# Sums, counts, node keys and slot numbers of a graph network's scatter mean, laid out otherwise in PSUM

### What is the reference?

```python
def _srgnn_conv(x, W, b, src, dst, num_nodes):
    xl = x @ W.T + b
    msgs = xl[src]
    agg = segment_sum(msgs, dst, num_segments=num_nodes)
    cnt = segment_sum(ones(src.shape[0]), dst, num_segments=num_nodes)
    return agg / maximum(cnt, 1.0)[:, None]
...
input_in  = _srgnn_conv(hidden, W_in, b_in, src, dst, n)     # 6250 nodes, 256 columns
input_out = _srgnn_conv(hidden, W_out, b_out, dst, src, n)
# GRU gates from [input_in, input_out] and hidden, then the routed experts
```

### Which lines change?

The 512-column product becomes two: the high half and then the low half go into the same 256 columns of one bank. Each ring slot gets 16 more values, the first of which is 1.0, so that the low product has 257 columns and the last one is the count. The mean is then one ScalarE scaling of the sums; VectorE's addition of the two halves is gone, as is its wait for ScalarE. Two banks come free. The node keys move from SBUF to one of them, and a copy of the slot numbers (0, 1, 2, ...) that the second sort compares with to the other. Each visit of a batch ends with one more product of one column, of zeros.

```diff
-        node_key = sb("node_key", [P, 2, P], F32)
+SLOT = 2 * D + 16
-        ring = sb("ring", [P, RING, 2 * D], F16)
+        ring = sb("ring", [P, RING, SLOT], F16)
-        sums, counts = (banks[4], banks[6]), (banks[5], banks[7])
+        sums = (banks[4][:, 0:D + 1], banks[6][:, 0:D + 1])
+        counts = (banks[4][:, D:D + 1], banks[6][:, D:D + 1])
+        node_key = banks[5][:, 0:2 * P].rearrange("p (a m) -> p a m", a=2)
+        iota_bank = banks[7].bitcast(F16)[:, 0:STEPS]
...
-                        out=rings[d][:, i % ring_slots[d], :], out_offset=None, in_=table[:],
+                        out=rings[d][:, i % ring_slots[d], 0:2 * D], out_offset=None, in_=table[:],
...
-            def hi_mean_step(q, k):
+            def mean_step(q, k, dest):
                 act.wait_ge(S["inv_ready"], q)
-                a.activation(hi_mean[:], sums[k][:, 0:D], ACT.Copy, scale=inv_count[:, 1:2]
-                             ).then_inc(S["hi_mean_ready"], 1)
+                a.activation(dest, sums[k][:, 0:D], ACT.Copy, scale=inv_count[:, 2 * k + 1:2 * k + 2]
+                             ).then_inc(S["evac_done"], 1)
...
-                    ins = e.tensor_scalar(slots, iota_cols[:], slot_of[d][:, bass.ds(t, 1)], 2.0,
+                    ins = e.tensor_scalar(slots, iota, slot_of[d][:, bass.ds(t, 1)], 2.0,
                                           ALU.is_le, ALU.mult)
...   # later_groups passes iota_bank as iota, first_groups passes iota_cols
-                v.wait_ge(S["hi_mean_ready"], j + (d * BUCKETS + 1))
-                e.scalar_tensor_tensor(out=dest, in0=sums[k][:, D:2 * D], scalar=inv_count[:, 1:2],
-                                       in1=hi_mean[:], op0=ALU.mult, op1=ALU.add).then_inc(S["evac_done"], 1)
...   # likewise in out_means of the second direction
-                        summed = t.matmul(sums[k][:, :], oh, rows, start=False, stop=False, skip_group_check=True)
-                        ins = t.matmul(counts[k][:, 0:1], oh, ones_col[:], start=False, stop=False,
-                                       skip_group_check=True)
+                        t.matmul(sums[k][:, 0:D], oh, high, start=False, stop=False, skip_group_check=True)
+                        ins = t.matmul(sums[k], oh, low, start=False, stop=False, skip_group_check=True)
                         if q == BATCH - 1 and frees:
-                            summed.then_inc(S["slot_done"], BATCH)
-                    ins.then_inc(S["node_onehot_used"], 1)
+                            ins.then_inc(S["slot_done"], BATCH)
+                    t.matmul(counts[k], zeros16[:, 0:P], ones_col[:], start=False, stop=False,
+                             skip_group_check=True).then_inc(S["node_onehot_used"], 1)
```

More of the change, by code:

```diff
@@ L183, in gnn_moe_program @@
         bucket_key = sb("bucket_key", [P, NB + 1], F32)
-        node_key = sb("node_key", [P, 2, P], F32)
         decode_work = [carve("live", [NS], I32) for _ in range(3)]
-        at["live"] = max(at["live"], LIVE + WIDE_RING * D)
+        at["live"] = max(at["live"], LIVE + WIDE_RING * SLOT // 2)
         gather_row_0 = carve("live", [NS], I32)
         receiver_0 = carve("live", [NS])
-        assert at["live"] - 2 * NS >= LIVE + WIDE_RING * D
+        assert at["live"] - 2 * NS >= LIVE + WIDE_RING * SLOT // 2
         onehot_bucket = carve("live", [2, NS], F16)
@@ L212, in gnn_moe_program @@
         ring_at = -(-nc.sbuf_base // 32) * 32
-        ring = sb("ring", [P, RING, 2 * D], F16)
-        rings = (ring[:], over(region_at + 4 * LIVE, [WIDE_RING, 2 * D], F16))
+        ring = sb("ring", [P, RING, SLOT], F16)
+        rings = (ring[:], over(region_at + 4 * LIVE, [WIDE_RING, SLOT], F16))
         ring_slots = (RING, WIDE_RING)
         inv_count = sb("inv_count", [P, 4], F32)
-        hi_mean = sb("hi_mean", [P, D], F32)
         mean_b = sb("mean_b", [P, D], F32)
@@ L311, in gnn_moe_program @@
                  "decoded  turn owners_marked owners_summed rows_landed slot_done "
-                 "node_onehot_used key_ready node_onehot_ready bucket_done inv_ready hi_mean_ready "
+                 "node_onehot_used key_ready node_onehot_ready bucket_done inv_ready "
                  "inv_step evac_done fold_in fold_zero small_in fold_summed bias_folded fold_done experts_in x_used "
@@ L632, in _, with spill_mean @@
                 first_columns(FIRST_TURNS + s_ * ROW_TURNS, FIRST_TURNS + (s_ + 1) * ROW_TURNS)
-            def spill_mean(j, k):
-                hi_mean_step(j + 1, k)
+            def spill_mean(j, k, spilled=None):
+                act.wait_ge(spill_landed[k], (j // 2 if spilled is None else spilled) * 16 + 16)
+                act.sem_inc(S["turn"], 1)
+                mean_step(j + 1, k, mean_a_t[:, k, :])
                 act.wait_ge(S["evac_done"], j + 3)
@@ L652, in bucket_columns @@
                 later_columns(r, ends[0], ends[1])
-                spill_mean(r * TURN + (SORT_BUCKET + n_ - 1), (n_ + 1) % 2)
+                spill_mean(r * TURN + (SORT_BUCKET + n_ - 1), (n_ + 1) % 2,
+                           r * (TURN // 2) + (SORT_BUCKET + n_ - 1) // 2)
                 later_columns(r, ends[1], ends[2])
@@ L713, in out_mean @@
             def out_mean(r, o):
-                hi_mean_step(r * 2 + (BUCKETS + o + 1), 0)
+                mean_step(r * 2 + (BUCKETS + o + 1), 0, mean_b[:])
             def rz_values(r, o):
@@ L991, in _, with sort_step @@
             slots_and_rows(0)
-            def sort_step(d, t, i, words, slots):
+            def sort_step(d, t, i, words, slots, iota):
                 ins = e.tensor_scalar(words, iota_cols[:, 0:P], row_of[d][:, bass.ds(t, 1)],
@@ L1008, in later_groups @@
                         sort_step(1, r * (sum(BURST) * TURN * GROUP) + (g * GROUP + i), i, row_word[:, buf, :],
-                                  slot_step[:, buf, :])
+                                  slot_step[:, buf, :], iota_bank)
             def decode_rows(d):
@@ L1053, in decode_receivers @@
                 s2 = decode_rooms[d][2]
+                if d == 1:
+                    e.memset(rings[1][:, :, 2 * D:2 * D + 1], 1.0)
                 v.wait_ge(S["owners_summed"], d + 1)
@@ L1060, in decode_receivers, with first_groups @@
                 v.wait_ge(S["decoded"], 2 * d + 2)
-            def first_groups(first, last):
+            def first_groups(first, last, iota):
                 with v.Fori(first, last) as r:
@@ L1068, in first_groups @@
                             k = g_ * GROUP + i
-                            sort_step(0, r * SORT_BUFS + k, i, row_word[:, k, :], slot_step[:, k, :])
-            first_groups(0, FIRST_TURNS)
+                            sort_step(0, r * SORT_BUFS + k, i, row_word[:, k, :], slot_step[:, k, :], iota)
+            first_groups(0, FIRST_TURNS, iota_cols[:])
             row_scales()
+            v.wait_ge(S["fold_done"], 2)
+            step(e.tensor_copy(banks[7][:, 0:STEPS // 2], iota_cols[:].bitcast(F32)))
+            e.memset(ring[:, :, 2 * D:2 * D + 1], 1.0)
             for s_ in range(LN_GROUPS):
-                first_groups(FIRST_TURNS + s_ * ROW_TURNS, FIRST_TURNS + (s_ + 1) * ROW_TURNS)
+                first_groups(FIRST_TURNS + s_ * ROW_TURNS, FIRST_TURNS + (s_ + 1) * ROW_TURNS, iota_cols[:])
                 low_rows(s_)
@@ L1109, in more_onehots, with mean_a @@
                         visit(b)
[L1111 to L1115, removed]
+            def mean_a(j, k):
+                v.wait_ge(S["bucket_done"], j + 1)
+                e.tensor_scalar(has_edge[:, bass.ds(j, 1)], counts[k], 1.0, None, ALU.min)
+                e.tensor_scalar(inv_count[:, 2 * k:2 * k + 1], counts[k], 1.0, LO_SCALE, ALU.max, ALU.mult
                                 ).then_inc(S["inv_step"], 1)
-                v.wait_ge(S["inv_step"], j + (d * BUCKETS + 1))
-                e.reciprocal(inv_count[:, 1:2], inv_count[:, 0:1]).then_inc(S["inv_ready"], 1)
-                v.wait_ge(S["inv_ready"], j + (d * BUCKETS + 1))
-                v.wait_ge(S["hi_mean_ready"], j + (d * BUCKETS + 1))
-                e.scalar_tensor_tensor(out=dest, in0=sums[k][:, D:2 * D], scalar=inv_count[:, 1:2],
-                                       in1=hi_mean[:], op0=ALU.mult, op1=ALU.add).then_inc(S["evac_done"], 1)
[L1125 to L1130, removed]
+                v.wait_ge(S["inv_step"], j + 1)
+                e.reciprocal(inv_count[:, 2 * k + 1:2 * k + 2], inv_count[:, 2 * k:2 * k + 1]).then_inc(S["inv_ready"], 1)
             def rank_bucket(j, before, after):
@@ L1135, in rank_bucket @@
                 if j:
-                    mean_a(j - 1, (j - 1) % 2, (j - 1) // 2)
+                    mean_a(j - 1, (j - 1) % 2)
                 more_onehots(begun)
@@ L1144, in sort_bucket @@
                 later_groups(r, ends[0], ends[1])
-                mean_a(r * TURN + (SORT_BUCKET + n_ - 1), (n_ + 1) % 2, r * (TURN // 2) + (SORT_BUCKET + n_ - 1) // 2)
+                mean_a(r * TURN + (SORT_BUCKET + n_ - 1), (n_ + 1) % 2)
```

(27 more changed lines are left out.)

### What does the profiler show before the change?

One profiled execution on the slowest core, in us unless ns is written; L12 is line 12 of the kernel. 1 busy time (PEld: TensorE's weight loads), 2 busy tenths in 40 slices (PEclk: granted clock), 3 DMA queues, 4 the chain that ended last, 5 costly groups with the idle time before them and its releaser, 6 DMA issues. The chain is left out here.

```text
span 3045.6 us, 60812 instructions
## 1 busy us (share of the span) xinstructions
PE 2501.0 (82%) x14509; PEld 1546.6 (51%) x14510; DVE 1771.6 (58%) x5419; ACT 1213.4 (40%) x1940; POOL 2136.2 (70%) x2101
## 2 busy tenths in 40 slices
PE   5899994667899998988958887888788887599895
PEld 2355552223445454544525555555555555377774
DVE  8877775765555555555635666667576766522221
ACT  6377770005666666666601111111111211044443
POOL 0377776765777777777777777777777777267875
PEclk9999997878999999999968999999899999599998
DMA  5011101335333333333334444444444444135553
GB/s 170 10 35 38 50 18 51 100 88 158 106 107 108 105 106 101 107 107 106 109 112 122 130 130 128 123 126 126 129 129 126 128 124 120 41 62 80 79 79 52
DMA packets 176190, 298.86 MB, mean 98 GB/s; under 512 B 49731, under 2 KB 121412, under 8 KB 176070
## 3 DMA queue, kind: packets, MB, share of 16 engines
q0 software_dynamic: 104512, 234.02, 29.6%
q10 hardware_dynamic: 49718, 41.41, 4.3%
q1 hardware_dynamic: 21840, 22.20, 2.3%
HBM read 255.56 MB, written 41.91 MB: 98 GB/s over the span
## 5 line engine op out<-in xcount | busy, mean ns | idle before, releaser
L441 POOL DMA_INDIRECT ring<-split_rows,live x782 | 784.5, 1003 | 289.1 <-issue 233.2
L441 POOL DMA_INDIRECT over<-split_rows,gather_row x782 | 774.8, 991 | 238.5 <-issue 231.3
L1640 PE MATMUL bank<-over,over 128*128 128x393 f16 x5184 | 897.8, 333 | 15.7 <-ACT over L615 15.7
L1640 PEld LDWEIGHTS bank<-over,over 128*128 128x128 f16 x5184 | 505.3, 99 | 385.0 <-ACT over L615 16.7
L615 ACT ACTIVATE over<-live,live 128x788 f16<-128x788 f16 x588 | 504.0, 938 | 258.4 <-PE bank L1640 175.5
L402 POOL DMA_INDIRECT list<-sort,sort x272 | 283.0, 1040 | 204.7 <-DVE sort L979 114.8
L1716 PE MATMUL bank<-over,dense 128*128 x976 | 290.9, 401 | 159.2 <-SPq L529 87.4
L1716 PE MATMUL bank<-ring,dense 128*128 x976 | 288.3, 403 | 115.0 <-SPq L529 70.3
L1717 PE MATMUL bank<-ones_col,dense 128*128 128x1 f16 x1952 | 331.8, 170 | 0.0
L995 DVE TENSOR_SCALAR over<-iota_cols,live,live 128x128 f32<-128x128 f16 x784 | 233.4, 350 | 139.6 <-PE bank L1640 139.4
L607 ACT ACTIVATE hi_mean<-bank,inv_count 128x256 f32<-128x256 f32 x98 | 46.5, 475 | 580.2 <-DVE inv_count L1118 323.7
(11 more groups left out here) (305 smaller groups left out, 3518.7 us busy)
## 6 DMA issues: line engine op xcount, KB each, us to landing
norm<-in_x SPq DMA_DIRECT2D x20, 640.0 KB
ring<-split_rows,live POOLq DMA_INDIRECT x782
over<-split_rows,gather_row POOLq DMA_INDIRECT x782, 2.7
split_rows<-over SPq DMA_DIRECT2D x10, 640.0 KB, 3.4
dense<-in_x ACTq DMA_DIRECT2D x50, 128.0 KB, 2.2
dense<-in_edge_means ACTq DMA_DIRECT2D x50, 128.0 KB, 2.9
out<-dense ACTq DMA_DIRECT2D x25, 256.0 KB, 2.4
routed_rows<-dense ACTq DMA_DIRECT2D x25, 256.0 KB
```

Source lines behind the costliest of these rows:

```text
L441: g.indirect_dma_start(out=rings[d][:, i % ring_slots[d], :], out_offset=None, in_=table[:], in_offset=bass.IndirectOffsetOnAxis(ap=gather ...
L1640: ins = t.matmul(bank[h][:, 0:HS + 1], rows_(half), slots(h), start=False, stop=False, skip_group_check=True)
```

### How long did it take before?

| what | before |
|---|---|
| time, median of 3 runs | 3040.43 us (3040.27 to 3041.02) |
| the profiled execution's own time, and its span | 3047.64 us, 3045.6 us |
| busy: TensorE, VectorE, ScalarE, GpSimd | 82%, 58%, 40%, 70% |
| first direction's gathers, second direction's gathers | about 509 to 1569 us, 1569 to 2590 us |
| one product of 128x512 and one count column, start to start | 0.24 us (1005.37 to 1005.61 us) |
| one 128x256 gate product, start to start, same columns summed | 0.12 us (1808.15 to 1808.27 us) |
| TensorE's wait for gathered rows, 900 to 1592 us | 56.4 us |
| TensorE's wait for gathered rows, 1592 to 2600 us | 87.1 us |
| second sort's slot comparison on VectorE (L998, 128x788 f16) | 0.427 us, 196 times |
| GpSimd's wait for free slots, 540 to 900 us / 900 to 2600 us | 41.5 us / 13.6 us |

### What did the forecast say?

The prediction took GpSimd's gathers to set the pace from 509 to 2590 us. Gains of 26 + 28 us from freed gathers and 4 us from VectorE's means, 58 us in all, gave 2982 us, range 2955 to 3015.

### What happened to the run time?

Slower: a run takes 1.4% more time than it did.

The changed kernel takes 3083.53 us (median of 4 runs, 3077.19 to 3093.86) against 3040.72 us before: a ratio of 1.0144, 95% interval 1.0113 to 1.0175. It is slower by 43 us; 2982 us were predicted. The profiled execution took 3093.86 us, the longest of the four, with a span of 3092.1 us against 3045.6 us before. TensorE's mean granted clock is 0.926 of full speed against 0.922 before, and 0.92 in both from 1570 to 2600 us, so the clock isn't where the time went.

What follows compares the result with a forecast made beforehand.

Steps and rivals of the forecast that it cites:

- the term for the products: TensorE's sums: two products of 256 and 257 columns take 2 x 0.12 us against 0.24 us, changing the sum under 20 us.
- the gathers' pace: From 509 to 2590 us GpSimd's gathers, 782 per direction issued nearly back to back, set the pace; TensorE waits for rows.
- The step that held: Gathers in both directions: node keys in PSUM remove most hold-up beside VectorE's comparisons, gaining about 26 us and 28 us.
- The strongest way to the slower side: PSUM operands free GpSimd of nothing, slot comparisons' 84 us more reach TensorE: 3068 us; chance of slower 0.08.
- The 4 us forecast from VectorE's lighter means: First buckets, where GpSimd waits for slots: VectorE loses the addition and its wait, about 1.1 us a bucket, gaining 4 us.

### Why was the prediction wrong?

**The cause of the loss** is TensorE's instruction stream. In the traces before and after, the products of the sums with an operand at an address that depends on the loop's counter have register programs (2,440 before, 4,392 after), and those with fixed addresses alone, 1,952 before and 488 after, have none. Splitting the 512-column product gave each tile a second operand of the first kind, and the trace shows 1,952 more register programs, four to each visit, which is one pass over a batch of four tiles (10 in a pass of the loop instead of 6). Two visits shown in the traces start 1.62 us apart before and 2.12 us after. Over all passes that waited for no semaphore, the loop's instructions took 1.56 us before and 2.09 us after (medians), and 4 x 0.124 us of that is the added programs. With both halves of the rows read from a constant tile at a fixed address, and all else of the change kept, a visit took 1.26 us and the kernel 2968.92 us. With three computed addresses put into the old kernel's count columns alone, a visit took 1.81 to 2.03 us and the kernel 3056.08 us.

**The step that failed** is the term for the products: "two products of 256 and 257 columns should take 2 x 0.12 us, as the gate products do, against 0.24 us for the old pair; the sum changes by less than 20 us over 1,952 pairs and lies under the gathers' pace". The price came from products of another kind. The array does take such a pair in 0.22 us where the instruction stream has run ahead of it, but in the loop a pair took 0.28 us, and the idle time ahead of each visit grew from 0.5 to 0.8 us. The gate products, from which the 0.12 us came, have fixed addresses, and the trace before records no register program for the 1,764 of them (L1780 to L1782); the 1,952 products that read gathered rows have 2,440, one or two each. Over 488 visits, 0.5 us each is 244 us more for TensorE, an upper estimate, as visits right behind a burst of the sort lose less. It had 143.5 us of waits for rows between 900 and 2600 us, of which 56.3 us are left after the change; the rest of the growth passed on to GpSimd, whose waits for free slots rose from 55 to 166 us. So the sums no longer lay under the gathers' pace.

**What the profile before had shown of it.** TensorE's waits named "issue", 81.8 us in 183 pieces between 900 and 2600 us, always ahead of a visit's first product. They are idle time that ends with no report of landed rows. Together with the 1.56 us that a pass through the loop's instructions takes, they say that, wherever the rows had landed, the loop was bound by its instructions before the change already. The prediction read only the waits for rows as slack and left these out.

The trace after shows how far the instruction stream stands ahead of the array. Of the visit whose products start at 1002.29 us, behind the sort's burst, the last of its nine register programs ended at 1000.91 us, 1.38 us before the first product started, and its products are 0.11 us apart. In the visit at 1801.03 us, the program of the first low half starts at 1801.06 us and its product at 1801.16 us, 0.10 us later, and products are 0.125 to 0.16 us apart.

**The step that held** is the gathers. It was forecast that gathers are held up beside VectorE's comparisons with two SBUF operands, and that node keys in PSUM free them, for 54 us. With the node keys and slot numbers in PSUM alone and the products of the sums as they were, the kernel took 2984.94 us, 57 us less than before. That is also where the forecast of 2982 us came out: the memory moves alone give it. In the full change the gathers' own time fell by 65 us, and the kernel's time rose all the same. In the timelines single gathers took 1.44 and 1.33 us beside the comparisons before, and 0.95 us beside the same comparisons with their keys in PSUM.

**The strongest way to the slower side** was sought in the wrong place: in PSUM operands that free GpSimd of nothing, and in a slot comparison that slows by 84 us in all and reaches TensorE. The slot comparison from PSUM went from 427 to 622 ns, 38 us in all and not 84 us, and the kernel with the memory moves alone, which has this cost too, lost nothing that shows. The 4 us forecast from VectorE's lighter means were not tested by themselves. With the full change the first buckets' waits for slots grew, from 41.5 to 63.1 us between 500 and 900 us.

**Open.** The kernel with fixed row addresses took 16 us less than the one with the memory moves alone; how that divides between shorter visits and lighter means was not measured. No version was tried that reads the gathered rows with fewer computed addresses.

### What carries over to other kernels?

Price a product from rows with the same kind of operand: here one at a computed address brought 0.124 us of register work and issue that no busy row shows, so count the addresses when a product in a loop is split. "Issue" ahead of the first product of each pass was the sign that the engine's instructions, and not the array, set the loop's pace; waits for data on the same engine are slack only for as long as they last. A change of two parts whose terms lie on different engines should be priced part by part, since the gain of one can vanish in the other's wait: here the memory moves were 57 us faster alone, and both parts together 43 us slower.

### What did the runs show of the hardware?

- Nine products of 256, 257 and 1 columns took 1.26 us a visit with their rows at a fixed address and 2.12 us with rows at computed ones, at the same granted clock of 1.00 (products 0.27 to 0.28 us long in both).
- A low half's register program and the issue of its product took 0.124 us of TensorE's instruction stream, and at a granted clock of 0.50 visits still started 2.18 and 1.97 us apart.
- VectorE's f16 comparison of 128x788 took 622 ns with its tensor in PSUM and 427 ns from SBUF: slower, but by less than half.
- A one-hot comparison of 128x512 f32 took 688 ns with its keys in PSUM against 693 ns from SBUF, so this move cost VectorE nothing. Gathers on GpSimd kept 0.95 us beside it, against 1.44 and 1.33 us with the keys in SBUF.
